# A four-layer transformer stack on one core: 19 blocks of 256 and 4 of 128 rows in the second mixture, rows scattered to slots, exponentials of one head

## The edit

It has three parts.

1. Mixture 2 gets 19 blocks of 256 rows and 4 of 128 in place of 23 of 256. An expert whose rest after full blocks is at most 128 rows gets a small block for it, as long as there are small ones; `schedule_steps` has 50 instructions in place of 21. The small blocks stand between the large ones (`turns`), the last of them at the end.
2. The causal phase scatters the rows (from `ys`, 1 KB each) to slots, where it scattered their numbers; the copy of the tokens and the table go, and a block's rows are loaded as in mixture 3. Slots that no row reaches have to hold zeros: 79 transfers of 256 KB write them in the context phase, on SP, for mixture 3 too, whose zeros leave the final phase. In both mixtures SP waits for the first block's rows before it loads the second block's weights.
3. In the context phase a `score` step is one head, with three banks, and an exponential 512 columns; the shared steps get two banks, and `take_bank` waits for the use before the last.

```diff
-BLOCKS = (2 * TOKENS + E2 * (BLOCK - 1)) // BLOCK
+SMALL, SMALLS = P, 4
+BIGS = 2 * TOKENS // BLOCK + 3
+BLOCKS = BIGS + SMALLS
...
+turns = sorted(range(BLOCKS), key=lambda n: n + 0.5 if n < BIGS else (n - BIGS + 1) * BIGS / SMALLS + 0.1)
+shapes2 = [(P, P) if n < BIGS else (SMALL,) for n in turns]
...
             def load_rows(i):
                 slot = place(pool, i, "slot")
-                for t in range(nt):
-                    pool.dma_start(k["xg"][0:tiles[t], i % RX, t, :], tokens[bass.ds(slot + starts[t], tiles[t]), :])\
+                for t, n in enumerate(shapes[i]):
+                    pool.dma_start(k["xg"][0:n, i % RX, t, :], slots[bass.ds(slot + starts[t], n), :])\
                         .then_inc(x_in[i % RX], 16)
...
-                    nc.gpsimd.indirect_dma_start(
-                        out=k["xg"][0:tiles[t], i % RX, t, :], out_offset=None, in_=tokens[:, :],
...
             load_weights(0)
+            sp.wait_ge(x_in[0], arrived(0))
...
-                        ins = nc.tensor.matmul(m.ps[:, 2 + n % 4, 0:rows], k["w1"][:, i % 2, c, f * P:(f + 1) * P],
-                                               k["xt"][:, i % 2, c, :], start=(c == 0), stop=(c == DC - 1))
+                        ins = nc.tensor.matmul(m.ps[:, 2 + n % 4, 0:rows[i]], k["w1"][:, i % 2, c, f * P:(f + 1) * P],
+                                               k["xt"][:, i % 2, c, 0:rows[i]], start=(c == 0), stop=(c == DC - 1))
...
                             g.indirect_dma_start(
-                                out=table[:, :],
+                                out=slots[:, :],
                                 out_offset=bass.IndirectOffsetOnAxis(ap=k["targets"][:, t, c:c + 1], axis=0),
-                                in_=m.token_ids[:, t:t + 1], in_offset=None).then_inc(k["scattered"], 16)
+                                in_=m.ys[:, j, t - j * NT, :], in_offset=None).then_inc(k["scattered"], 16)
...
-    BANK_M, BANK_O, BANK_P = 2, 3, 4
+    BANK_O, BANK_P, BANK_M = 2, 3, 6
+    SCORES, SLOTS = 3, 8
+    PIECES = 6
...
-        for s in range(PAIRS_OF):
-            order.put(at + LAG + 2 * s + 0.1, "score", j, s)
+        for s in range(UNITS):
+            order.put(at + LAG + s + 0.1, "score", j, s)
...
+                if j and (kind, n) in (("krows", 0), ("qrows", 1)):
+                    for blank in blanks[sent:sent + PIECES]:
+                        sp.dma_start(blank, m.zero[:].unsqueeze(1).to_broadcast([P, 2, D])).then_inc(k["cleared"], 16)
+                    sent += PIECES
...
-                if used[0]:
-                    last = shared[used[0] - 1]
+                if used[0] >= 2:
+                    last = shared[used[0] - 2]
                     pe.wait_ge(freed[last[0]], upto(*last))
...
-                    nc.scalar.activation(k["probs"][:, u % 4, :, :], m.ps[:, at:at + 2, :], ACT.Exp)\
+                    nc.scalar.activation(k["probs"][:, u % SLOTS, :], m.ps[:, BANK_P + u % SCORES, :], ACT.Exp)\
...
-        @block.sync
-        def _(sp):
-            sp.wait_ge(k["blank"], 1)
-            for e in range(E2):
-                sp.dma_start(slots[e * CAPACITY:(e + 1) * CAPACITY, :].rearrange("(p n) d -> p n d", p=CAPACITY // NC),
```

More of the change, by code:

```diff
@@ L625, in schedule_steps @@
-    link(nc.vector.tensor_tensor(k["s_hot"][:], k["s_hot"][:], over(k["s_move"][:], choices), ALU.mult))
-    link(nc.vector.tensor_reduce(k["s_moved"][:], k["s_hot"][:], AX_X, ALU.add))
-    nc.vector.tensor_tensor(m.pair_rows[:].rearrange("p t c -> p (t c)"), k["s_moved"][:],
-                            m.pair_slots[:].rearrange("p t c -> p (t c)"), ALU.add)
-def sparse_mixture_stage(nc, m, tag, tiles, blocks, place, tokens, table, results, w1, b1, w2, b2, aside=None):
-    rows = sum(tiles)
-    nt = len(tiles)
-    starts = [sum(tiles[:t]) for t in range(nt)]
+    link(v.tensor_copy(k["s_count_i"][:], m.used2[:]))
@@ new lines, in schedule_steps, with sparse_mixture_stage @@
+    link(v.tensor_tensor(k["s_limit"][:], places, k["s_limit"][:], ALU.is_ge))
+    link(v.tensor_tensor(k["s_jumped"][:], k["s_jumped"][:], k["s_limit"][:], ALU.mult))
+    link(v.tensor_tensor(k["s_moved"][:], k["s_moved"][:], k["s_jumped"][:], ALU.add))
+    v.tensor_tensor(m.pair_rows[:].rearrange("p t c -> p (t c)"), k["s_moved"][:], places, ALU.add)
+def sparse_mixture_stage(nc, m, tag, shapes, bases, place, slots, results, w1, b1, w2, b2, aside=None):
+    blocks = len(shapes)
+    rows = [sum(tiles) for tiles in shapes]
+    most, nt = max(rows), max(len(tiles) for tiles in shapes)
+    starts = [0, P, 2 * P]
+    first = [sum(len(tiles) for tiles in shapes[:i]) for i in range(blocks + 1)]
@@ L640, in sparse_mixture_stage @@
     RX, RO = 3, 4
     bufs = (("w1", [P, 2, DC, FF], F32), ("w2", [P, 2, FC, D], F32), ("b1", [P, 2, FC], F32), ("b2", [P, 2, D], F32),
-            ("ids", [P, RX, nt], I32), ("xg", [P, RX, nt, D], F32), ("xt", [P, 2, DC, rows], F32),
-            ("hidden", [P, 2, FC, rows], F32), ("res", [P, RO, D], F32))
-    sems = ("ids0 ids1 ids2 xg0 xg1 xg2 wa0 wa1 wb0 wb1 st0 st1 st2 st3 turned xt_out chunk relu outs added step")
-    units = [(i, t) for i in range(blocks) for t in range(nt)]
+            ("xg", [P, RX, nt, D], F32), ("xt", [P, 2, DC, most], F32),
@@ L719, in _ @@
             for r in range(RO):
-                sp.wait_ge(stored[r], 16 * len(range(r, len(units), RO)))
+                sp.wait_ge(stored[r], 16 * len(range(r, first[blocks], RO)))
         @block.tensor
@@ L1576, in _, with causal_phase @@
                     split(j, n, k["qf"], k["qp"], k["qsplit"], k["qrest"], kind)
-def causal_phase(nc, m, loc, w, weights, tokens, table, results):
+def causal_phase(nc, m, loc, w, weights, slots, results):
     UNITS = H * NT
@@ L1653, in causal_phase @@
             order.put(at + 99.4 + 1.5 * part, "proot", j, part)
-        order.put(at + 110, "pcopy", j)
         for c in range(DC):
```

297 lines of the change are left out of this document (156 added, 141 removed).

## What the kernel has to compute

```
x = x + L0_xcond(layernorm(x), ctx, ...)   # 16 heads over ctx, scores scaled by tau, plus delta
x = x + L0_ffn(layernorm(x), ...)          # its experts have room for 4 // 16 = 0 tokens: a layernorm is left
x = x + L1_xcond(layernorm(x), ctx, ...)   # as L0
x = x + L1_ffn(...)                        # 16 experts, two per token, shared expert
x = x + L2_xcond(...)                      # window attention
x = x + L2_ffn(...)                        # causal attention, then mixture 2
x = x + L3_xcond(...)                      # window attention
x = x + L3_ffn(...)                        # mixture 3: one of 8 experts, with a capacity
```

```
topv, topi = top_k(flat @ gate_W, 2);  w = softmax(topv)
h  = relu(flat @ W1[e] + b1[e])        # 256 -> 1024
eo = h @ W2[e] + b2[e]                 # 1024 -> 256
out = y + layernorm(sum over the token's two experts of w * eo)
```

## Baseline

| | |
|---|---|
| runs, median (lowest to highest) | 2049.82 us (2046.37 to 2051.36) |
| profiled execution | 2049.68 us |
| its span | 2048.1 us |
| PE busy | 1611.8 us (79%) |
| DVE, ACT, POOL busy | 880.8, 755.0, 652.5 us |

### Profiler output for the unedited kernel

How to read it: one execution, slowest core, us unless ns; L and a number is a source line. 1 busy time by engine, 2 the same in 40 slices (tenths; PEclk the granted TensorE clock), 3 DMA queues, 4 the chain that set the end, 5 groups by cost and what they waited for, 6 DMA issues and landing times. The chain is left out here.

```text
span 2048.1 us, 25468 instructions
## 1 busy us (share of the span) xinstructions
PE 1611.8 (79%) x8294; PEld 990.4 (48%) x8294; DVE 880.8 (43%) x2305; ACT 755.0 (37%) x1342; POOL 652.5 (32%) x1126
## 2 busy tenths in 40 slices
PE   6798988989999669637788987199999954728993
PEld 3233333333333437524444543188888843616772
DVE  3466665666665564333466665111111117520011
ACT  2365655665656204212444554022222222311210
POOL 2542544554210245443424321232222023031003
PEclk8899999999999689956898998599999975658997
DMA  5632322323220614415515220255656541015432
GB/s 152 105 61 48 49 32 44 53 32 55 41 32 1 177 12 135 105 36 62 80 25 73 32 43 22 98 169 176 202 176 202 166 143 46 3 54 166 159 107 88
DMA packets 154962, 177.35 MB, mean 87 GB/s; under 512 B 29528, under 2 KB 138125, under 8 KB 154833
## 3 DMA queue, kind: packets, MB, share of 16 engines
q1 hardware_dynamic: 138545, 145.64, 30.3%
q0 software_dynamic: 13696, 27.60, 5.0%
q10 hardware_dynamic: 2592, 2.49, 0.4%
HBM read 110.99 MB, written 25.96 MB: 67 GB/s over the span
## 5 line engine op out<-in xcount | busy, mean ns | idle before, releaser
L1470 DVE TENSOR_REDUCE ctxat_mx<-banks 128x1 f32<-128x512 f32 x512 | 334.1, 687 | 188.2 <-PE banks L1248 187.5
L1418 ACT ACTIVATE ctxat_probs<-banks 128x1024 f32<-128x1024 f32 x256 | 260.8, 1023 | 173.6 <-PE banks L1269 168.8
L769 ACT ACTIVATE mx_hidden<-banks,mx_b 128x256 f32<-128x256 f32 (+1 forms) x248 | 120.9, 487 | 443.0 <-PE banks L744 443.0
L756 PE MATMUL banks<-mx_w,mx_hidden 128*128 128x256 f32 (+1 forms) x1120 | 251.2, 383 | 4.0 <-ACT mx_hidden L769 1.2
L744 PE MATMUL banks<-mx_xt,mx_w 128*128 128x256 f32 (+1 forms) x992 | 238.2, 399 | 1.7 <-DVE mx_xt L780 1.7
L756 PEld LDWEIGHTS banks<-mx_w,mx_hidden 128*128 128x128 f32 (+1 forms) x1120 | 203.3, 184 | 45.6 <-ACT mx_hidden L769 10.2
L1248 PE MATMUL banks<-ctxat_ks,ctxat_qs 99*128 99x512 bf16 x512 | 190.1, 390 | 29.9 <-DVE ctxat_mx L1470 25.3
L744 PEld LDWEIGHTS banks<-mx_xt,mx_w 128*128 128x128 f32 x992 | 191.0, 193 | 44.1 <-issue 4.9
L2073 DVE TENSOR_REDUCE causal_mx<-banks 128x1 f32<-128x128 f32 (+3 forms) x256 | 119.5, 488 | 119.0 <-PE banks L1835 116.3
L1269 PE MATMUL banks<-ctxat_qs,ctxat_ks 101*128 101x512 bf16 x512 | 153.9, 382 | 1.4 <-DMA ctxat_qs<-ctxat_mt 0.8
L1248 PEld LDWEIGHTS banks<-ctxat_ks,ctxat_qs 99*128 99x128 bf16 x512 | 49.5, 97 | 204.0 <-DVE ctxat_mx L1470 147.2
(11 more groups left out here) (502 smaller groups left out, 2609.2 us busy)
## 6 DMA issues: line engine op xcount, KB each, us to landing
mx_w<-in_m_w SPq DMA_DIRECT2D x62, 1024.0 KB, 6.8
ctxat_ks<-ctxat_kp SPq DMA_DIRECT2D x96, 128.0 KB
ctxat_qs<-ctxat_qp SPq DMA_DIRECT2D x96, 128.0 KB, 4.6
results<-mx_res SPq DMA_DIRECT2D x62, 128.0 KB, 1.7
causal_ks<-causal_kp SPq DMA_DIRECT2D x48, 128.0 KB, 4.6
causal_qs<-causal_qp SPq DMA_DIRECT2D x48, 128.0 KB, 6.9
results<-expert_res SPq DMA_DIRECT2D x46, 128.0 KB, 2.1
mx_b<-in_m_b SPq DMA_DIRECT2D x31, 128.0 KB, 7.1
```

What stands on the lines that cost most here:

```text
L756: ins = nc.tensor.matmul(m.ps[0:tiles[t], 6 + u % 2, 0:D], k["hidden"][:, i % 2, f, starts[t]:starts[t] + tiles[t]], k["w2"][:, i % 2, f, ...
L769: nc.scalar.activation(k["hidden"][:, i % 2, f, :], m.ps[:, 2 + n % 4, 0:rows], ACT.Relu, bias=k["b1"][:, i % 2, f:f + 1]).then_inc(k["rel ...
L1418: nc.scalar.activation(k["probs"][:, u % 4, :, :], m.ps[:, at:at + 2, :], ACT.Exp)\
L1470: v.tensor_reduce(k["mx"][:, g % 2, n // HG % NT, n % HG:n % HG + 1], m.ps[:, u % 2, :], AX_X, ALU.max)\
```

## A guess before measuring

PE was taken to set the pace in the context phase and mixture 2, with idle stretches between stages. Gains of 14.0 + 6.9 + 7.3 + 10 = 38.2 us from 2049.7 gave 2011.5, said as 2011 us; range 1984 to 2042.

## Timing with the edit

The edit saved 3.0% of the run time.

| | median, us | lowest to highest | against the kernel before on the same chip |
|---|---|---|---|
| before | 2049.47 | 2046.37 to 2051.36 | |
| after | 1986.88 | 1984.08 to 1989.49 | 0.9696 (0.9678 to 0.9714) |
| after, repeated on another chip | 1986.81 | 1984.11 to 1990.31 | 0.9705 (0.9691 to 0.9719) |

The change gains 62.6 us; 38.2 had been forecast. Where they come from is read by cutting the profiled runs at the same events. The last column but one is the profile of the repeated run; the gain is that of the first profile, and each stretch begins where the one above it ends.

What follows compares the result with a forecast made beforehand.

Steps and rivals of the forecast that it cites:

- Small blocks: Mixture 2: four 128-row blocks halve only the second product, 3.5 us each, 14.0 us gained; the first product saves nothing.
- The first rival: Mixture 2: a small block's first product halves too, because only columns count; 14 us more, 1997 us; 13%.
- The bound of 28 us: Mixture 2: upper bound of the small blocks' gain, if the first product halved as well.
- Seam: Last scatter to mixture 2's first weight load: 1 KB rows shorten 13.9 us to 7.0, gaining 6.9 us; bounds 2 to 7.
- Mixture 3's 7.0 us: Gap from last scatter to first weight load ahead of mixture 3, taken as the new gap before mixture 2.
- Start of mixture 2: First weight load to first product: plain loads replace the gather, 10.5 instead of 17.8 us, gaining 7.3; bounds 5 to 9.
- Context phase: Two shared banks gain 15.5 of 20.5 us of PE's waits; new order loses 5, exponentials 0.5; net 10 us gained.
- The late value step: Context phase: the last score stands before the value step and delays it 0.21 us per affected stretch, 5 us lost.
- The second rival: Context phase gives nothing or loses: shared-bank stalls become waits for DVE; 2021 to 2036 us, say 2027; 18%.
- Zeros: Context phase: 79 pieces of 256 KB on SP's queue, in bursts of six lasting 7.0 us, taken to cost nothing.
- The third rival: Context phase: bursts of zeros hold up rows of maxima, 5.6 us at each of 13 bursts, 73 us; 2084 us; 4%.
- Small things at nothing: Token copy, row-table fill and final-phase zeros removed, one memset added: together -2 to +1 us.

Runs made afterwards that it cites:

- experiment 1: The changed kernel with its four blocks of 128 rows computed as blocks of 256: 2016.2 us, 0.9817 of the kernel before.
- experiment 2: The changed kernel with small blocks streaming only 64 of their 128 rows through the first product: 1993.3 us in one run.
- experiment 3: The changed kernel with causal-phase scatters writing 4-byte numbers to a table of their own instead of 1 KB rows to slots: 2018.0 us, 0.9814 of the kernel before.
- experiment 9: The changed kernel with the last 17 steps of DVE's block table moved into mixture 2: 1984.6 us, 0.9702 of the kernel before.
- 10: The changed kernel with zeros in bursts of 12 pieces instead of 6, and 40 unused semaphores in the final phase: 1987.4 us, 0.9698 of the kernel before.
- experiment 6: The changed kernel with each context-phase value step put ahead of the score right before it: 1978.0 us, 0.9673 of the kernel before.
- experiment 5: The changed kernel with the context phase waiting for the last use of a shared bank, as if there were one: 2011.3 us, 0.9827 of the kernel before.
- experiment 8: The kernel before with one more wait on DVE ahead of each context-phase select, on a count long reached: 2044.4 us, 0.9975 of the kernel before.
- experiment 7: The changed kernel with two buffers for the context phase's reciprocals in place of the wait added to DVE's selects: 1981.0 us, 0.9688 of the kernel before.

## Review

### Why the prediction was right or wrong, step by step

*Small blocks: wrong, 14.0 forecast, 27.5 by experiment 1.* The step that failed is "128 columns cost 0.2175 to 0.219 us against 0.219: I take nothing for it". The row was right and its clock was not looked at: the earlier trace rows come from a stretch at 0.50, the block from one at 1.00, where the pieces with 128 columns took 0.112 us. The first rival, given 13%, held, and only just: with 64 columns its reason, that columns alone count, fails (experiment 2). The bound of 28 us was the value. The weights stayed hidden, as forecast.

*Seam: 4.3 for 6.9.* The mechanism held: 4-byte landings made the old seam long (6.8 us for 2.4, and 10.7 in experiment 3). Mixture 3's 7.0 us did not carry over, because what follows the landing takes 8.1 us here and 5.5 there; the kernel before had these 8.1 us already. They are not the table (12.9 us in the trace for 13.7 forecast, and covered, experiment 9), nor the number of semaphores (10). Why this change of stage takes 2.6 us longer stays open.

*Start of mixture 2: 8.5 for 7.3,* within its bounds.

*Context phase: 10.1 for 10, and 2.8 more ahead of the first maximum, and the match is luck: two errors cancel.* The bank is worth 22.2 us within the phase, not 15.5; the rest of the change loses 12.1 (with one bank), not 5.5. The late value step, forecast at 5 us, is 6.2 (experiment 6, with two banks). The other 5.9 us are not separated by a run; the new waits for ACT, 6.2 us for the sums and 2.9 for exponentials, are candidates. The 2.8 us ahead of the first maximum, which the prediction does not have, go with the bank too (experiment 5). The second rival, waits that only change their name, fell: DVE's did not grow.

*Zeros: right but for one wait.* PE waits once for a row of maxima at the first burst, 3.6 us (1.7 in the repeated run), where the kernel before waited 0.8 us without zeros; longer bursts bring no more. The third rival fell.

*"Small things at nothing": wrong twice.* The width of the writes was priced at the seam alone; the same eight scatters per batch stood in flight beside the causal phase's rows of maxima, 10.8 us. No term and no rival had this: with the first rival's 14 us the sum is 1997 us, and the time is 10 us less. And the wait added to DVE's selects, which the prediction did not price, comes with a stall in mixture 1. In the ten profiles of the kernel after and its variants that have it, the two choices are 11.0 to 16.3 us apart and mixture 1 takes 295 to 305 us; in the two without, 7.0 and 7.7 apart and 292 and 294 us. The kernel before takes 295.2 us without a stall, so the length alone does not tell its price.

That this wait causes the stall is not shown, as experiment 8 did not bring it about. That it is a wait for DVE's code, as experiment 7 had it, the trace speaks against: in the ten profiles PE's signal for the logits comes 4.7 to 10.0 us after its product's row ends, and DVE goes on within 0.03 us of it; in the two without, it comes 1.5 and 0.7 us late. The page "Runtime: NRT & Kernel Launch" of the Trainium skill, section "Instruction fetch mechanics", has code arrive in blocks of 16 KiB and a crossing mostly hidden; no row here shows one that is not. POOL's 4-byte scatters of mixture 1 are in flight there, as in the kernel before; whether they hold back PE's signal, as they do that of a row in the causal phase, is untested.

The stretches sum to 60.6 us, 22.4 more than forecast: 12.4 in mixture 2, 10.8 in the causal phase, 2.8 ahead of the context phase, 2.2 in the final phase (no run separates these) and 2.2 in four small places, less 5.4 in mixture 1 and 2.6 at the seam.

### What to carry to other kernels

Before a duration from one stretch is used in another, read the granted clock of both; here a float32 piece took 0.2175 us at 0.50 and 0.110 us at 1.00. Halving the rows of a float32 block from 256 to 128 halves both products, but with 64 columns in the first the piece of 0.11 us stays. A change that makes small scattered writes wide is to be looked for wherever small urgent transfers run beside them, not only where the scatters are waited for. When the seam of one stage is taken for another, take its two parts, landing and change of stage, one by one.

### What the runs showed of the hardware that was not expected

While eight scatters of 4-byte numbers were in flight, with the DMA engines moving 0 to 2 GB/s in most slices, an 8 KB row of another queue was signalled 10.8 us after its issue, though its packets were over after 1.5 us; beside eight scatters of 1 KB rows it took 1.9 us. PE's signal for a product came 6.7 and 7.6 us after the end of the product's row in the two profiles of the kernel after, and 0.01 us after it in the kernel before; why is open. From the landing of the last scatter to the next stage's first weight load pass 8.1 us ahead of mixture 2 in every profile, the kernel before's too, and 5.5 us ahead of mixture 3 (5.7 with 40 semaphores more). The added waits of experiment 8 made the kernel before 0.25% faster, not slower; why is open.
